# Softplus in three parts and tanh behind a decay in the scan loop; routing in two parts, begun beside the last block's chain

**Trace summary.** The page is one execution under the profiler, slowest core; times in us unless marked ns, Lnnn a source line. Parts: engine busy times, 40 slices in busy tenths (PEclk is TensorE's granted clock), DMA queues, the critical chain, the costliest instruction groups (busy, mean ns, idle before and its releaser), DMA issues. The chain is left out here.

```text
span 3227.9 us, 48915 instructions
## 1 busy us (share of the span) xinstructions
PE 2738.2 (85%) x13980; PEld 1691.2 (52%) x13981; DVE 1874.9 (58%) x3023; ACT 1603.9 (50%) x3533; POOL 1763.7 (55%) x1031
## 2 busy tenths in 40 slices
PE   4579999966889889888889888986666599999998
PEld 3457777742223323323333332331265599999998
DVE  2322233224999999999999999999577411111111
ACT  1212332224777777777777777776333233332332
POOL 5401111105677888888888887788367433333333
PEclk9869999987889889889889889988755699999999
DMA  4310000002323223333322333322033577777775
GB/s 120 96 40 10 15 15 15 10 15 100 122 101 116 95 92 111 111 112 111 103 89 96 112 111 111 109 99 95 7 141 101 142 160 164 161 163 164 160 163 114
DMA packets 169127, 320.36 MB, mean 99 GB/s; under 512 B 27716, under 2 KB 108189, under 8 KB 168774
## 3 DMA queue, kind: packets, MB, share of 16 engines
q1 hardware_dynamic: 140230, 286.95, 29.8%
q0 software_dynamic: 28800, 32.40, 6.0%
HBM read 247.28 MB, written 59.49 MB: 95 GB/s over the span
## 5 line engine op out<-in xcount | busy, mean ns | idle before, releaser
L1959 DVE TENSOR_TENSOR_SCAN ps<-ps,arena 128x1024 f32<-128x1024 f32 x384 | 878.2, 2287 | 90.7 <-ACT ps L1499 74.0
L803 POOL TENSOR_TENSOR arena<-arena 128x1024 f32<-128x1024 f32 x336 | 785.8, 2358 | 59.4 <-PE ps L1294 27.8
L1499 ACT ACTIVATE ps<-arena,nega 128x255 f32<-128x255 f32 x1536 | 634.4, 458 | 3.6 <-DMA arena<-dt_scratch 3.6
L1967 DVE TENSOR_TENSOR arena<-ps,arena 128x1024 f32<-128x1024 f32 x384 | 469.3, 1222 | 11.2
L739 POOL DMA_INDIRECT out_dram<-arena x136 | 212.0, 1559 | 465.7 <-DVE arena L2004 334.6
L976 PE MATMUL ps<-arena 96*128 96x128 f32 x3264 | 388.7, 276 | 0.0
L976 PEld LDWEIGHTS ps<-arena 96*128 96x128 f32 x3264 | 384.5, 193 | 0.0
L1294 PE MATMUL ps<-arena,fold 128*32 128x256 f32 x3072 | 266.2, 433 | 130.0 <-DVE arena L1967 127.9
L1234 PE MATMUL ps<-arena,wconv 128*96 128x512 f32 (+1 forms) x704 | 360.6, 643 | 2.3 <-ACT arena L1598 2.3
L2004 DVE TENSOR_SCALAR arena<-ps,arena 128x192 f32<-128x192 f32 x136 | 56.8, 418 | 512.8 <-PE ps L992 512.8
L1441 ACT ACTIVATE arena<-ps 128x768 f32<-128x768 f32 x136 | 110.2, 810 | 454.4 <-PE ps L976 454.4
(11 more groups left out here) (262 smaller groups left out, 3975.4 us busy)
## 6 DMA issues: line engine op xcount, KB each, us to landing
arena<-w_dram SPq DMA_DIRECT2D x136, 576.0 KB, 4.9
arena<-dt_scratch SPq DMA_DIRECT2D x96, 512.0 KB, 3.9
arena<-u_scratch SPq DMA_DIRECT2D x96, 512.0 KB, 5.1
arena<-bc_scratch SPq DMA_DIRECT2D x120, 256.0 KB, 3.6
arena<-slots_scratch SPq DMA_DIRECT2D x136, 97.0 KB, 3.5
dt_scratch<-arena SPq DMA_DIRECT2D x96, 128.0 KB
u_scratch<-arena SPq DMA_DIRECT2D x96, 128.0 KB
out_dram<-H SPq DMA_DIRECT2D x16, 384.0 KB, 2.6
```

Of the source, the lines that this page charges most:

```text
L803: nc.gpsimd.tensor_tensor(quarters(hb[k % HRING]), quarters(ub[q % 2]), state_row(Bb[j][m], k), ALU.mult)\
L1499: last = nc.scalar.activation(quarter(buf, s)[:, 1:SEQ], quarter(dtb[q % 2], s)[:, 1:SEQ], ACT.Exp, scale=nega[:, c:c + 1])
L1959: V.tensor_tensor_scan(out=da, data0=da, data1=buf, initial=0.0, op0=ALU.mult, op1=ALU.add).then_inc(scan.sem, 1)
L1967: V.tensor_tensor(quarters(hb[k % HRING]), quarters(decay_buf(k)), state_row(Cb[j][k % GROUPS], k), ALU.mult).then_inc(hc.sem, 1)
```

**Old kernel.**

| | before |
|---|---|
| median of 3 runs | 3234.18 us (3231.82 to 3234.4) |
| profiled execution, its time / span | 3229.97 us / 3227.9 us |
| busy in the span | PE 85%, DVE 58%, ACT 50%, POOL 55% |
| scan phase, first to last scan | 767.6 to 2286.4 us |
| all idle time of DVE before scans | 90.7 us, of it 74.0 us released by ACT's decay |
| one body, from the dt copies to the next block's | 1499.38 to 1594.94 us |
| ACT: x_proj's output is copied at / next decay starts | 1581.69 us / 1582.19 us |
| last block's chain ends (last op of its layer norm on DVE starts) | 2333.49 us |
| first positions matmul of routing / of block 3 | 2353.09 us / 2387.84 us |
| routing, 2400 to 2450 us: busy | PE 30.72, DVE 36.75, ACT 16.82, POOL 39.96 us of 50 |
| same stretch, granted TensorE clock | 0.50 |
| first transposes of the expert phase on PE | 2551.71 us |

**Computes.**

```python
# selective scan (in _L1_attn_ref), d_inner 384, d_state 16, per token
dt = jax.nn.softplus(dt @ m_dt_w + m_dt_b)
dA = jnp.exp(dt[..., None] * A)
h = dAt * h + dBxt                       # scan over the sequence
y = (einsum(hs, Cm) + m_D * xm) * jax.nn.silu(z)
gate = jax.nn.sigmoid(x_gcn @ gate_gcn_w + gate_gcn_b + (x_mamba @ gate_mamba_w + gate_mamba_b))
fused = gate * x_gcn + (1.0 - gate) * x_mamba
out = _layernorm(fused @ out_w + out_b + residual, norm2_w, norm2_b)
# mixture of experts (in _L1_ffn_ref), after two layer norms
probs = jax.nn.softmax(tokens @ router_w, axis=-1)
topw, topi = jax.lax.top_k(probs, 2)     # 8 experts, weights renormalised
out = residual + sum of the two chosen experts' silu(x @ w1) @ w2, weighted
```

**Modification.** In the scan body ScalarE loads a set with Exp and Tanh after SiLU, and the decay of the next step follows at once; the copy of x_proj's output and tanh come behind it. Softplus is cut in three parts at steps 13, 14 and 15, with a load of the set with Exp and Ln ahead of its Ln. In the routing the inverse root moves from GpSimd's pow to Ln and Exp on ScalarE; the 22 counted steps of a block become 18 (pick_first, pick_second) and 4 (slots_dve), the four of block i-1 standing between the two picks of block i; TensorE does the logits before the positions. The routing of blocks 0 to 2, and the start of block 3's, stand between the steps of the last block's chain, and the constants of the routing are loaded once the scan phase's last product by B is made.

```diff
-            sp.wait_ge(tail_o.sem, tail_o.at(NB - 1))
+            sp.wait_ge(dbx.sem, dbx.at(NB - 1))
             sp.sem_inc(s_alone, 1)
             for dst, name in ((rout, "router"), (tri, "tri"), (below, "below"), (allones, "allones"),
                               (tokno, "tokno"), (run, "first_slots"), (caps, "first_slots"), (padrow, "padrow"), (blockno, "blockno")):
                 sp.dma_start(dst, d[name]).then_inc(s_wd, 16)
+            sp.wait_ge(tail_o.sem, tail_o.at(NB - 1))
+            sp.sem_inc(s_alone, 1)
...
-        def root_d(gp, i, p):
-            gp.wait_ge(pv_d.sem, pv_d.at(i))
-            nc.gpsimd.tensor_tensor(rsD[p], pvD, exps_half[:, 0:8].rearrange("p (a b) -> p a b", a=2),
-                                    ALU.pow).then_inc(rs_d.sem, 1)
...
+            send_slots(gp, 0, 0)
             root_o(gp, NB - 1)
-
-            for i in (0, 1):
-                root_d(gp, i, i)
-            with gp.Fori(0, NB // SENDS - 1) as q:
+            for j in range(1, SENDS):
...
                     if k == 12:
                         x_proj(pe, i + 1, 1 - j)
-                    if k == 14:
+                    if k == 13:
...
-            for m in range(KT):
-                mamba_out(pe, NB - 1, 1, m, False)
-            for m in range(KT):
-                gate_pe(pe, NB - 1, m)
+            router_T_pe(pe, 0, 0)
+            mamba_out(pe, NB - 1, 1, 0, False)
+            pe.wait_ge(s_wd, 16 * 9)
+            logits_pe(pe, 0)
+            mamba_out(pe, NB - 1, 1, 1, False)
+            router_T_pe(pe, 1, 1)
+            gate_pe(pe, NB - 1, 0)
+            logits_pe(pe, 1)
+            gate_pe(pe, NB - 1, 1)
+            positions_pe(pe, 0)
+            router_T_pe(pe, 2, 2)
             out_pe(pe, NB - 1, False)
-
-            pe.wait_ge(s_wd, 16 * 9)
-            router_T_pe(pe, 0, 0)
-            logits_pe(pe, 0)
-            with pe.Fori(0, NB // SENDS - 1) as q:
+            logits_pe(pe, 2)
+            positions_pe(pe, 1)
+            router_T_pe(pe, 3, 3)
+            logits_pe(pe, 3)
+            positions_pe(pe, 2)
+            router_T_pe(pe, 4, 0)
+            logits_pe(pe, 4)
+            positions_pe(pe, 3)
+            with pe.Fori(1, NB // SENDS - 1) as q:
                 for j in range(SENDS):
                     router_T_pe(pe, SENDS * q + j + 1, (j + 1) % SENDS)
+                    logits_pe(pe, SENDS * q + j + 1)
                     positions_pe(pe, SENDS * q + j)
-                    logits_pe(pe, SENDS * q + j + 1)
             for j in range(SENDS):
                 if j + 1 < SENDS:
                     router_T_pe(pe, NB - SENDS + j + 1, j + 1)
+                    logits_pe(pe, NB - SENDS + j + 1)
                 positions_pe(pe, NB - SENDS + j)
...
+        def root_act(act, i, p):
+
+            act.wait_ge(mv_d.sem, mv_d.at(i))
+            act.wait_ge(rs_d.sem, rs_d.at(i - 1))
+            nc.scalar.activation(pvD[:, 0, :], mvD[p][:, :, 1], ACT.Ln, bias=eps1)
+            nc.scalar.activation(pvD[:, 1, :], mvD[p][:, :, 1], ACT.Ln, bias=eps2, scale=1.0 + EPS)\
+                .then_inc(pv_d.sem, 1)
+            act.wait_ge(pv_d.sem, pv_d.at(i))
+            act.wait_ge(coef_d.sem, coef_d.at(i - 2))
+            nc.scalar.activation(rsD[p], pvD, ACT.Exp, scale=-0.5).then_inc(rs_d.sem, 1)
...
+        def exp_tanh_table(act):
+            nc.scalar.preload_act_table_set("exp_and_others")
...
+        def softplus_exp_act(act, i):
             act.wait_ge(sp_abs.sem, sp_abs.at(i))
             nc.scalar.activation(sp1, sp1, ACT.Exp, scale=-1.0).then_inc(sp_exp.sem, 1)
+
+        def softplus_log_act(act, i):
             act.wait_ge(sp_exp.sem, sp_exp.at(i))
             nc.scalar.activation(sp1, sp1, ACT.Ln, bias=1.0).then_inc(sp_log.sem, 1)
...
                 if k == 11:
                     if front:
                         xm_silu_act(act, i + 1, 1 - j)
+                    exp_tanh_table(act)
+                if k == 12:
+                    if front:
+                        low_act(act, i + 1)
                     if back:
                         tanh_act(act, i - 1)
-                    exp_ln_table(act)
-                    if front:
-                        low_act(act, i + 1)
                 if k == 17:
                     z_silu_act(act, i)
                     exp_ln_table(act)
-                if back and k == 12:
+                if back and k == 13:
                     half_act(act, i - 1)
-                if front and k == 14:
-                    softplus_act(act, i + 1)
+                if front:
+                    if k == 13:
+                        softplus_act(act, i + 1)
+                    if k == 14:
+                        softplus_exp_act(act, i + 1)
+                    if k == 15:
+                        exp_ln_table(act)
+                        softplus_log_act(act, i + 1)
...
+            root_act(act, 0, 0)
+            root_act(act, 1, 1)
+            rows_act(act, 0, 0)
+            mo_act(act, NB - 1, 0)
+            probs_act(act, 0)
+            mo_act(act, NB - 1, 1)
+            rows_act(act, 1, 1)
+            root_act(act, 2, 0)
+            gate_act(act, NB - 1, 0, False)
+            gate_act(act, NB - 1, 1, False)
             tanh_act(act, NB - 1)
             half_act(act, NB - 1)
+            exp_ln_table(act)
+            probs_act(act, 1)
+            rows_act(act, 2, 2)
+            root_act(act, 3, 1)
             var_o_act(act, NB - 1)
+            probs_act(act, 2)
             nb_o_act(act, NB - 1)
             onorm_act(act, NB - 1)
-
-            rows_act(act, 0, 0)
-            with act.Fori(0, NB // SENDS - 1) as q:
+            rows_act(act, 3, 3)
+            root_act(act, 4, 0)
+            probs_act(act, 3)
+            rows_act(act, 4, 0)
+            root_act(act, 5, 1)
+            with act.Fori(1, NB // SENDS - 1) as q:
                 for j in range(SENDS):
                     probs_act(act, SENDS * q + j)
                     rows_act(act, SENDS * q + j + 1, (j + 1) % SENDS)
+                    root_act(act, SENDS * q + j + 2, j % 2)
             for j in range(SENDS):
                 probs_act(act, NB - SENDS + j)
                 if j + 1 < SENDS:
                     rows_act(act, NB - SENDS + j + 1, j + 1)
+                if j + 2 < SENDS:
+                    root_act(act, NB - SENDS + j + 2, j % 2)
...
+        def diff_dve(dve, i):
             for ev in (mo_kept, gcn_kept, gt_ready):
                 dve.wait_ge(ev.sem, ev.at(i))
             V.tensor_tensor(xg, xg, xmb[0:KP], ALU.subtract).then_inc(diff.sem, 1)
+
+        def fuse_dve(dve, i):
+
...
         def stats_d(dve, i, p):
+            dve.wait_ge(mv_d.sem, mv_d.at(i - 1))
             for t in range(TPB):
                 last = V.bn_stats(stD[:, t, :], H[:, bass.ds(i * TPB + t, 1), :].rearrange("p t f -> p (t f)"))
             last.then_inc(st_d.sem, 1)
@@ -2055,11 +2105,6 @@
             for t in range(TPB):
                 last = V.bn_aggr(mvD[p][:, t, :], stD[:, t, :])
             last.then_inc(mv_d.sem, 1)
-            dve.wait_ge(mv_d.sem, mv_d.at(i))
-            dve.wait_ge(rs_d.sem, rs_d.at(i - 1))
-            V.tensor_scalar(pvD[:, 0, :], mvD[p][:, :, 1], EPS, None, ALU.add)
-            V.tensor_scalar(pvD[:, 1, :], mvD[p][:, :, 1], 1.0 + EPS, EPS * EPS, ALU.mult, ALU.add)\
-                .then_inc(pv_d.sem, 1)
 
...
+        def pick_first(dve, i, j, more=True, q=None):
+
+            step = stepper(dve, gsteps, i, [0])
             dve.wait_ge(lg_ready.sem, lg_ready.at(i))
             step(V.tensor_copy(lg, ps[:, 2, 0:TPB * EXP].rearrange("p (t e) -> p t e", t=TPB)))
             step(V.tensor_reduce(lmax, lg, AX.X, ALU.max))
             step(V.tensor_tensor(lg, lg, lmax.unsqueeze(2).broadcast_to([P, TPB, EXP]), ALU.subtract))
-            if more >= 1:
+            if more:
                 xn_d_dve(dve, i + 1, (j + 1) % 2, (j + 1) % SENDS, q)
+
+        def pick_second(dve, i, j, more=True):
+
+            n = [3]
+            step = stepper(dve, gsteps, i, n)
...
+        def slots_dve(dve, i, j):
+
+            n = [0]
+            step = stepper(dve, gtail, i, n)
             dve.wait_ge(pos_ready.sem, pos_ready.at(i))
             step(V.tensor_tensor(pos, ps[:, 3, 0:TPB * EXP].rearrange("p (t e) -> p t e", t=TPB),
                                  run.unsqueeze(1).broadcast_to([P, TPB, EXP]), ALU.add))
...
+            stats_d(dve, 0, 0)
+            stats_d(dve, 1, 1)
             y_dve(dve, NB - 1, 1, 2)
+            xn_d_dve(dve, 0, 0, 0)
+            V.memset(sel5[:, TPB:TPB + 1, :], 0.0)
+            dve.wait_ge(s_wd, 16 * 9)
+            pick_first(dve, 0, 0)
+            pick_second(dve, 0, 0)
+            pick_first(dve, 1, 1)
+            diff_dve(dve, NB - 1)
+            slots_dve(dve, 0, 0)
             fuse_dve(dve, NB - 1)
+            pick_second(dve, 1, 1)
             out_dve(dve, NB - 1, False)
             var_o_dve(dve, NB - 1)
+            pick_first(dve, 2, 2)
```

(76 more changed lines are left out.)

**Predicted.** The prediction took VectorE to bound the scan loop, and GpSimd's sends and the tables to set the end behind it. Its sum was 3234 + 13 - 45 = about 3202 us, likeliest 3201 us, range 3178 to 3222.

**Effect.** Change in run time: -1.5%.

The changed kernel takes 3185.47 us (median of 4 runs, 3183.38 to 3187.74), the kernel before 3233.18 us beside it. The ratio is 0.9854, with a 95% interval of 0.9841 to 0.9866: 1.5% faster, 48 us, of which 33 us had been forecast (3201 us, range 3178 to 3222).

A forecast was written before the change was run, and what follows sets the result against it.

The forecast's parts named there:

- the loss in the scan body: Scan loop: the decay's earlier start is given back by later decays, a third table load and late dt copies; +13 us over 15 blocks.
- the routing's 45 us: Routing behind the scans: -23 us from the root leaving GpSimd and -22 us from three blocks joining the end chain.
- 11.9 us a block for GpSimd: Routing before the change: root 1.67 us, gap 0.2 us and eight sends at 1.27 us occupy GpSimd each block.
- the saving for 13 blocks, 23 us: Routing: moving the root to ScalarE saves some 1.8 us for each of 13 blocks, -23 us.
- 9.9 us a block for VectorE: Routing after the change: VectorE needs 9.9 us a block, beside about 10.1 us on GpSimd.
- The interleaved chain: Last block's chain with three routing blocks: ends near 2358 instead of 2334 us; block 3 begins there, not at 2382.02; -22 us.

**Why the range held the time, and where the sum was off.**

The main cause of the gain is the routing: its root is off GpSimd, VectorE no longer waits for TensorE's logits, and three blocks of it run inside the last block's chain. With the scan body put back alone the kernel still took 3186.12 us, against 3185.47 with the whole change and 3233 before. Of the 48 us, 24 are the early start (with the chain run first and all else kept, the kernel took 3209.13 us). The other 24 are the pace of the loop: with the chain first, the 128 sends start over 162.9 us, and in the kernel before over 187.2 us. The measured time is 16 us below the forecast of 3201 us, and 13 of these are the loss in the scan body that did not come; that the routing's 45 us came out near was in part luck, since two errors of 12 us cancelled in it.

- **GpSimd's queue sets the pace.** The prediction took 11.9 us a block for GpSimd (its terms, root 1.67, gap 0.2 and eight sends at 1.27, add up to 12.0, as the gap behind the root is in place of one of the sends' own), and 10.1 without the root. The pace was right: the changed kernel sends without a gap, 10.2 us a block. The count was not. The prediction took the saving for 13 blocks, 23 us, but the last two blocks had no root ahead of their sends in the kernel before either. From the first send of block 3 to the last send it took 151.5 us before and 132.8 in the changed kernel, 18.7 us less. With an operation of the root's size put back into GpSimd's queue, and nobody waiting for it, the kernel took 3204.21 us, 18.7 us more.
- **Both limits had to fall.** With the root moved to ScalarE alone, the kernel of before took 3230.87 us, 0.9993 of its time. There VectorE waits 21.7 us in 11 blocks for the logits, and GpSimd then 20.4 us in 12 blocks for VectorE. The prediction's 9.9 us a block for VectorE was right, 9.7 to 9.8 us in the trace, once the four slot steps of a block stand between the two picks of the next. No run relieved VectorE alone from the old start. With the load back on GpSimd and all else changed the kernel took 3204.21 us, 29 us less than before, and the early start is 24 of these.
- **The interleaved chain was mis-sized.** It was to end near 2358 us and give 22 us; its last operation began at 2345.47 us, 12.0 us after the old start of 2333.49, and block 3 began at 2346.35 us, 35.7 us earlier than before. Three blocks of routing thus cost the chain 12 us rather than 24. Against the forecast this is 12 us more, and it was lost again: 4.3 us by the two blocks too many in the count above, and 7.8 us at the start. The first send of block 3 came 20.0 us behind VectorE's start of the block, where it had been 12.2, most of the difference a wait of VectorE of 6.52 us for one late send. So 35.7 less 7.8 and 18.7 of the sends make 46.6 us, and the expert phase began 46.7 us earlier; 45 had been forecast for the routing.
- **The scan body's loss of 13 us did not come.** The forecast: the decay after SiLU is ready early, its stall falls from 3.38 to 1.2 us, and then the decay of step 16 comes 1.1 us late and the dt copies 0.9 us, 13 us over 15 bodies. The stalls are where it put them, 1.21, 0.64 and 1.73 us, and the middle one is smaller than the 1.1 us it gave. But from the start of the SiLU table load to the dt copies the body takes 19.77 us and took 19.39: 0.38 us more instead of 0.9. A part of the error is likely the overlap of ScalarE's operations: from the load for SiLU to the end of Ln the durations add up to 20.68 us and take 19.73, and the forecast, which puts Ln's end at 1595.8 us and the load at 1575.55, allows 20.25. In the trace Abs starts at 1588.17 us and lasts 1.43, and the next operation starts at 1589.50, 0.10 us before its end. The Trainium skill, in "ScalarE: Activation LUTs", section "What ACT_TABLE_LOAD costs", says that back-to-back ACTIVATEs overlap by about 93 ns, and the trace agrees. The remaining 0.38 us came back in the rest of the body: the smaller waits for decays ahead of the SiLU of two neighbouring bodies came to 1.45 and 1.27 us before, and to 0.98 us in each after. First to last scan took 1518.8 us before and 1519.4 after.
- **A smaller wait is not a gain.** VectorE's wait for decays fell from 74.0 to 45.7 us over the phase, and the same phase took 25.8 us more of waits for Ln. With softplus whole again and tanh left behind the decay, the kernel took 3176.59 us, 8.9 us less than the changed one: cutting softplus in three, with decays and a table load in between, gives back what moving tanh brings. Of the 8.9 us, 6.2 lie between the first and the last scan, and most of these in the first five bodies.

What stays open is why the middle bodies take 95.4 and 95.7 us in turn in the kernel before, in the changed one and with softplus whole, where their stalls differ. TensorE's mean granted clock there is 0.91, 0.93 and 0.89, so it may be that the clock gives or takes the difference; no run held the clock, and this stays a guess.

**What to carry to other kernels.**

Where two engines have nearly the same time a block (11.9 us for GpSimd's queue, 11.7 for VectorE with its wait), relieving one gives nothing that can be told, here 0.9993; cost both before dropping one. An operation put behind a queue of eight sends makes its reader wait for the sends: the same 1.67 us root cost 19 us as mere load, and 53 us where VectorE needed its result for the next slots. Work on an idle stretch is worth what the bottleneck's queue gains by it, 24 us here, not how much earlier another engine starts, 29 us.

**What the runs showed of the hardware that was not expected.**

A table load cost its own 1.28 us and no more: SiLU ends at 1580.52 us, the load at 1580.54 us is followed by the decay's first operation at 1581.83, and the load for SiLU at 1577.38 us is followed by SiLU at 1578.68, each within 0.02 us of the load's end. The Trainium skill, in "ScalarE: Activation LUTs", section "What ACT_TABLE_LOAD costs", states 1283 ns for the load, which agrees, and about 1380 ns of drain for every switch, for which this trace has no room; the measured 1.28 us decides here.

An indirect send held GpSimd 0.96 us in most cases and the next one followed after 0.30 us, the same in all kernels; the longest took 1.86 us. The Trainium skill, in "DMA: Bandwidth & Descriptors", section "Latency and other measured facts", puts the first byte of a DMA made by GpSimd at about 1 us, for emission. The 0.96 us for which the instruction holds GpSimd is near that; when the first byte moved was not looked at.

Sends landed late beside a large load. VectorE's wait of 6.52 us at 2356.6 us is for the normalised rows of block 5, which go into the buffer of block 1, and so for the sends of block 1. The last of them began at 2347.57 us, 1.05 us behind the load of the expert weights, 4608 KB, which began at 2346.52 and took 16.6 us. This send landed after 15.4 us, at 2362.97, and VectorE went on at 2363.10. From issue to landing, for all sends of the changed kernel and then of the one with the chain first:

```profile
DMA to landing us min/median/max: 2.3/2.5/15.4
```

```profile
DMA to landing us min/median/max: 2.3/2.5/3.8
```

The windows of the changed kernel, columns as above:

```profile
2340.00:2350.00 10.00, 7.37 (x34) 7.05 (x34) 9.19 (x40) 3.33 (x9) 6.71 (x7) 0.50 0.47 161
2350.00:2360.00 10.00, 5.98 (x28) 5.62 (x26) 5.93 (x28) 4.85 (x11) 7.52 (x8) 0.50 0.97 379
```

With the chain run first the load began at 2335.53 us, well ahead of the first send at 2360.50, no send took over 3.8 us, and GpSimd had no gap. In the other kernels with the early start it came again: with the scan body put back, with softplus whole, and with an unused root among GpSimd's sends the longest send took 16.1, 16.8 and 15.9 us, and VectorE waited 7.31, 7.93 and 7.03 us at the same step. No run moved the load alone.
